# A graph attention kernel: the second step of an elu moves from VectorE to ScalarE

## The chip, the core and the metric

The kernel runs on one core of a Trainium2 chip. A core has five engines, each with its own queue of instructions that it works off in order: TensorE (PE in the profile; PEld is its weight load), VectorE (DVE), ScalarE (ACT), GpSimd (POOL) and SyncE (SP, which only issues transfers here). Engines wait for one another, and for their own earlier writes, on semaphores. The metric is the time of one execution on the device in microseconds (us), as the median of several runs. Before the change it is 2089.36 us, from three runs between 2084.59 and 2095.63 us.

## The reference, cut to what matters

Two graph layers over 50000 nodes with 128 features and 12500 edges, each followed by a residual and a layer norm. The first layer is itself two attention layers; the first of these has 8 heads of 64 features, and its output goes through an elu:

```
h = x @ W                                    # per head: 128 -> 64
score = (h @ a[:f])[src] + (h @ a[f:])[dst]
edge_e = exp(-leaky_relu(score, 0.2))
rowsum = segment_sum(edge_e, src)
msg = segment_sum(edge_e[:, None] * h[dst], src)
h_prime = msg / (rowsum[:, None] + 1e-16)
x_ = elu(h_prime)                            # 8 heads side by side: 512 features
```

elu(h) is h where h is positive and exp(h) - 1 elsewhere. Written without a choice it is max(h, 0) + (min(exp(h), 1) - 1), and this is also max(h, 0) - relu(1 - exp(h)).

## The kernel before, in words

The kernel sorts the edges by their source into 100 columns of 128 (one edge on each partition), and works them off in 25 turns of four columns (`U = 4`, `TURNS = 25`). Its stages are, in order: sorting; the first attention layer (turns of four columns, some 312 to 935 us of the span); the second attention layer; the message layer over the edges; and a two-layer network over all nodes. Nodes without edges take another path, in chunks of 512 rows: residual, elu and layer norm, and three such chunks are done beside each turn of the first attention layer.

The order of work is written out by hand, engine by engine, as one function `layer1(turn, k, use)` in each engine's block. Every engine goes through its list in this order, and waits on counted semaphores. For column j of a turn the steps are:

- TensorE multiplies the gathered x by all heads (`heads`, L1432) and VectorE multiplies by the edge's weight (`message`, L1029).
- TensorE sums edges of one source over the partitions (`add_up`, L1442 and L1443), carrying the last column's sum along; ScalarE copies the sum out of PSUM (`copy_agg`, L1692).
- VectorE adds 1e-16 to the weights' sum, takes the reciprocal and multiplies (`mean`, L1035, L1037, L1039). This gives `hp`, 128x512.
- ScalarE takes the exponential of `hp` into `hex_` (`exp_h`, L1697).
- VectorE takes the elu together in two operations (`elu`): min with 1 and minus 1 in place (L1045), then, once its own write has landed (`helu_half`), max of `hp` with 0 plus that (L1047).
- TensorE transposes the result (`turn_xx`, L1450), ScalarE copies it out (`copy_xx`, L1701), TensorE multiplies by the next layer's weights (`project`, L1457), and ScalarE copies the product into `g2s` (`copy_g2`, L1707 and L1708), from where GpSimd scatters it to memory (L721).

`hp` and `hex_` have two buffers each, by the parity of j.

Between these steps stand, on ScalarE, the exponential of a chunk's residual (`a_exp_of`, L1616), the four norm operations of a chunk (`a_norm_of`, L1627), the copy of transposed x for the next turn (`copy_xt`, L1682), small copies of index slots (L1671, L1674), and the exponential of the next turn's scores (`exp_scores`, L1687). On VectorE stand a chunk's residual sum in two operations (`a_sum_of`, L925 and L927; the first reads the exponential of L1616), its statistics (L932, L939), the leaky relu of the next turn's scores (`scores_of`, L1053 and L1055) and the comparison of keys (`same_keys`, L1023 and L1024). On TensorE the scores of the next turn (L1426) wait for a copy L1708 of this one, because they share a bank of PSUM.

In ScalarE's list each `exp_h` has work of other steps behind it: the first stands ahead of a residual's exponential and a copy of the sum, the second ahead of a copy of x, slot copies, `copy_g2` and a residual's exponential, the third ahead of a residual's exponential, a copy of the sum and `copy_g2`, the fourth ahead of the score exponentials, a chunk's norms and `copy_xx`.

Of the kernel before, what the change touches and what calls it, by code (L numbers as in the profile page):

```python
# [9 lines left out]
ACT = mybir.ActivationFunctionType  # L10
# [4 lines left out]
def build_gnn(nc, x, src, dst, edge_attr, W1g, a1g, W2g, a2g, W1m, b1m, W2m, b2m, epsm, out):  # L15
# [5 lines left out]
    U = 4  # L21
# [24 lines left out]
    with ctx:  # L46
        def sb(name, shape, dt=F32):
            return ctx.enter_context(nc.sbuf_tensor(name, shape, dt))
# [4 lines left out]
        def sem(name):  # L53
            return ctx.enter_context(nc.semaphore(name))
# [27 lines left out]
        ones = sb("ones", [128, 512])  # L82
# [160 lines left out]
        hp = hid_room[:, 0]  # L243
        hex_ = hid_room[:, 1]
# [21 lines left out]
        rsum_ready = sem("rsum_ready")  # L266
        hp_ready = sem("hp_ready")
        hex_ready = sem("hex_ready")
        helu_half = sem("helu_half")
        helu_ready = sem("helu_ready")  # L270
        xx_psum = sem("xx_psum")
        xx_ready = sem("xx_ready")
# [587 lines left out]
        def _(dve):  # L860
            v = nc.vector
# [180 lines left out]

            def elu(turn, j):
                dve.wait_ge(hex_ready, turn * U + (j + 1))
                v.tensor_scalar(hex_[:, j % 2], hex_[:, j % 2], 1.0, -1.0, ALU.min, ALU.add).then_inc(helu_half, 1)  # L1045
                dve.wait_ge(helu_half, turn * U + (j + 1))
                v.scalar_tensor_tensor(hex_[:, j % 2], hp[:, j % 2], 0.0, hex_[:, j % 2], ALU.max, ALU.add).then_inc(helu_ready, 1)  # L1047

            def scores_of(turn):
                dve.wait_ge(scores_psum, turn + 1)  # L1050
# [19 lines left out]
            def layer1(turn, k, use):  # L1070
# [16 lines left out]
                a_bias_of(turn + (TURNS + 1), w, slice(0, chunks_of(turn)))  # L1087
                message(turn, 2)
                elu(turn, 0)
                sums(0)  # L1090
                mean(turn, 1)
                parts(0)
                message(turn, 3)
                elu(turn, 1)
                moments(0)
                sums(1)
                mean(turn, 2)
                parts(1)
                elu(turn, 2)
                moments(1)  # L1100
                sums(2)
# [486 lines left out]
        def _(act):  # L1588
            a = nc.scalar
# [104 lines left out]

            def exp_h(turn, j):
                act.wait_ge(hp_ready, turn * U + (j + 1))
                a.activation(hex_[:, j % 2], hp[:, j % 2], ACT.Exp).then_inc(hex_ready, 1)  # L1697

            def copy_xx(turn, j):
                act.wait_ge(xx_psum, turn * U + (j + 1))  # L1700
# [19 lines left out]
            def layer1(turn, k, use):  # L1720
# [13 lines left out]
                if more:  # L1734
                    copy_xt(turn + 1, 0)
                exp_h(turn, 0)
                exps(0)
                copy_agg(turn, 1)
                exp_scores(turn, 3)
                copy_xx(turn, 0)  # L1740
                norms(0)
                exp_h(turn, 1)
                if more:
                    copy_xt(turn + 1, 1)
# [6 lines left out]
                copy_xx(turn, 1)  # L1751
                norms(1)
                exp_h(turn, 2)
                exps(2)
                copy_agg(turn, 3)
# [160 lines left out]
```

## Time and profile before

| what | value |
|---|---|
| median of three runs | 2089.36 us |
| profiled execution | 2094.37 us |
| its span, first to last instruction | 2092.5 us |
| PE busy | 1422.8 us, 68% |
| DVE busy | 1489.5 us, 71% |
| ACT busy | 1105.8 us, 53% |
| POOL busy | 1151.3 us, 55% |
| mean granted TensorE clock | 0.797 |

The span runs from the first to the last instruction of one execution that the hardware profiler recorded. Busy shares are means over all stages, and say little on one of them; the engines of the first attention layer are best read from its own stretch. The granted clock is TensorE's: 1.00 is 2.4 GHz and 0.50 is 1.2 GHz, its two levels, and a value between is a mean over time.

### The profile page before, as it was taken

The numbers are of one execution on the slowest core, as the hardware profiler recorded it, in microseconds if no ns is written. First come the engines' busy times: TensorE is split into PE (matmuls) and PEld (weight loads), VectorE is DVE, ScalarE is ACT, GpSimd is POOL, SyncE is SP. The second block draws the span as 40 slices with busy tenths as digits, with TensorE's granted clock in tenths as the row PEclk, the third lists the DMA queues.
The fourth block names the chain that finished last, engine by engine and source line by source line (L and its number), as shares of the span: only waits on it lengthen the run. The fifth ranks groups of instructions, "written<-read, shape, count | busy, mean of one in ns | idle before, by whom it ended". The sixth has DMA issues, their size and how long they took to land.

```text
span 2092.5 us, 35467 instructions
## 1 busy us (share of the span) xinstructions
PE 1422.8 (68%) x8172; PEld 1108.1 (53%) x8172; DVE 1489.5 (71%) x4938; ACT 1105.8 (53%) x3023; POOL 1151.3 (55%) x1076
## 2 busy tenths in 40 slices
PE   7666648888888888875555514443333379999998
PEld 3554436666666666664434314443333357777776
DVE  8999957877877878755556555555555448888887
ACT  0788826666666656652333321111111149999998
POOL 2466664444554545327777767777777733333332
PEclk9668759999999989895555555566666689999999
DMA  4588833333333333301111113333333445565563
GB/s 121 196 301 306 307 115 101 99 99 104 106 105 107 101 100 107 95 32 43 45 45 44 45 48 59 60 59 60 59 60 59 77 127 198 200 204 196 197 203 128
DMA packets 134719, 246.68 MB, mean 118 GB/s; under 512 B 33639, under 2 KB 47721, under 8 KB 131734
## 3 DMA queue, kind: packets, MB, share of 16 engines
q1 hardware_dynamic: 94678, 195.17, 27.1%
q0 software_dynamic: 40000, 51.04, 12.1%
q8 instruction: 15, 0.25, 0.1%
q14 instruction: 26, 0.21, 0.0%
HBM read 118.15 MB, written 123.17 MB: 115 GB/s over the span
## 4 chain that ended last, share of the span: by engine, by line
PE 36%; issue 20%; DVE 19%; POOL 14%; ACT 6%; DMA 3%; DVEq 1%; POOLq 0%; ACTq 0%; SPq 0%
PE pb L1571 8%; PE pb L1564 8%; POOL x_tab L768 4%; PE pb L1545 4%; POOL xs_room L811 4%; PE pb L1432 3%; POOL agg_tab L825 3%; DVE a_stat L932 3%; PE pb L1457 3%; PE pb L1557 2%; POOL g L758 2%; DVE ar L925 2%; PE pb L1450 2%; ACT ar L1627 1%; PE pb L1442 1%
## 5 line engine op out<-in xcount | busy, mean ns | idle before, releaser
L711 POOL DMA_INDIRECT xin<-in_x_dram,slots_a x200 | 208.7, 1044 | 268.9 <-issue 232.0
L1545 PE MATMUL pb<-hot,same 128*128 128x128 f32 x800 | 151.4, 376 | 284.9 <-DVE hot L1281 252.9
L1545 PEld LDWEIGHTS pb<-hot,same 128*128 128x128 f32 x800 | 146.9, 288 | 289.1 <-issue 289.1
L811 POOL DMA_INDIRECT xs_room<-x_tab,slots_d x200 | 196.3, 982 | 63.0 <-issue 61.2
L1571 PE MATMUL pb<-w2m,hid_room 128*128 128x128 f32 x1568 | 191.2, 275 | 0.8 <-DVE ar L1317 0.8
L1564 PE MATMUL pb<-agg,w1m 128*128 128x512 f32 x392 | 186.3, 598 | 1.5 <-ACT agg L1855 1.5
L1571 PEld LDWEIGHTS pb<-w2m,hid_room 128*128 128x128 f32 x1568 | 182.9, 192 | 1.5 <-DVE ar L1317 1.0
L825 POOL DMA_INDIRECT agg_tab<-xs_room,e_rows x100 | 157.8, 1578 | 38.6 <-issue 29.9
L1843 ACT COPY xs_room<-pb 128x512 f32<-128x512 f32 x25 | 14.7, 586 | 308.8 <-PE pb L1545 308.8
L1627 ACT ACTIVATE ar<-ar,a_bias,a_rstd 128x128 f32<-128x128 f32 x392 | 160.7, 482 | 0.2 <-DVE a_bias L944 0.2
L1872 ACT ACTIVATE xin<-ar,post_bias,post_rstd 128x128 f32<-128x128 f32 x392 | 160.1, 479 | 0.0
L1457 PEld LDWEIGHTS pb<-w2g,xx_t 128*128 128x128 f32 x800 | 103.8, 195 | 98.4 <-issue 91.0
L1457 PE MATMUL pb<-w2g,xx_t 128*128 128x130 f32 x800 | 113.3, 285 | 62.1 <-issue 51.8
L1860 ACT ACTIVATE hid_room<-pb,b 128x512 f32<-128x512 f32 x196 | 134.5, 686 | 24.2 <-PE pb L1564 24.2
L680 POOL DMA_INDIRECT meta_tab<-row_stage,move_idx x100 | 101.6, 1016 | 80.6 <-DVE move_idx L977 57.7
L721 POOL DMA_INDIRECT g_tab<-g2s,slots_c x100 | 100.2, 1002 | 82.6 <-ACT g2s L1708 50.6
L854 POOL TENSOR_TENSOR ax<-ax,b 128x512 f32<-128x512 f32 x50 | 64.4, 1290 | 133.1 <-DVE agg L1304 133.1
L854 POOL TENSOR_TENSOR ae<-ae,b 128x512 f32<-128x512 f32 x48 | 60.9, 1269 | 129.1 <-DVE agg L1304 129.1
L768 POOL DMA_INDIRECT x_tab<-x1s,slots_c x100 | 110.0, 1100 | 37.8 <-issue 29.7
L1442 PE MATMUL pb<-msg,same 128*128 128x260 f32 x400 | 127.0, 400 | 0.0
L758 POOL DMA_INDIRECT g<-g_tab,slots_b x100 | 106.4, 1064 | 36.6 <-issue 33.0
L1443 PE MATMUL pb<-agg,carry 128*128 128x260 f32 x400 | 122.9, 389 | 0.0
(227 smaller groups left out, 3896.7 us busy)
## 6 DMA issues: line engine op xcount, KB each, us to landing
g_tab<-same SPq DMA_DIRECT2D x23, 1105.0 KB, 4.3
agg_tab<-same SPq DMA_DIRECT2D x29, 872.0 KB
ax<-in_x_dram SPq DMA_DIRECT2D x98, 256.0 KB, 3.7
x_tab<-ar SPq DMA_DIRECT2D x98, 256.0 KB, 2.1
ar<-agg_tab SPq DMA_DIRECT2D x98, 256.0 KB, 2.9
out_dram<-xin SPq DMA_DIRECT2D x98, 256.0 KB, 2.4
ax<-x_tab SPq DMA_DIRECT2D x50, 256.0 KB, 2.7
ae<-x_tab SPq DMA_DIRECT2D x48, 256.0 KB, 2.7
```

The costliest lines, as they stand in the source:

```text
L711: gp.indirect_dma_start(out=rows[:, k, j], out_offset=None, in_=x, in_offset=bass.IndirectOffsetOnAxis(ap=slots_a[:, k, j, c:c + 1], axis= ...
L758: gp.indirect_dma_start(out=g[:, k, j], out_offset=None, in_=g2_tab, in_offset=bass.IndirectOffsetOnAxis(ap=slots_b[:, k, j:j + 1], axis=0 ...
L768: gp.indirect_dma_start(out=x1_tab, out_offset=bass.IndirectOffsetOnAxis(ap=slots_c[:, w, j:j + 1], axis=0), in_=x1s[:, w, j], in_offset=N ...
L811: gp.indirect_dma_start(out=rows[:, k, j], out_offset=None, in_=x1_tab, in_offset=bass.IndirectOffsetOnAxis(ap=slots_d[:, k, j, c:c + 1], ...
L825: gp.indirect_dma_start(out=agg_tab, out_offset=bass.IndirectOffsetOnAxis(ap=e_rows[:, k, j:j + 1], axis=0), in_=e_sum[:, k, j], in_offset ...
L1442: te.matmul(o, same[:, j], halves(msg[:, j % 2])[:, side], start=True, stop=False)
L1457: last = te.matmul(pb[3][0:P, 0:D + 2], xx_t[:, c], w2g[:, c], start=(c == 0), stop=(c == C2 - 1))
L1545: last = te.matmul(pb[k][0:P, j * D:(j + 1) * D], same4[:, k, i, j * P:(j + 1) * P], msg2[:, 0, i, 0:D], start=(i == 0), stop=(i == U - 1))
L1564: te.matmul(pb[5 + c][:, 0:G], w1m[:, c], hin_t, start=True, stop=True).then_inc(hid_psum, 1)
L1571: last = te.matmul(pb[7][0:P, j * D:(j + 1) * D], hid[:, k % 2, c, j * P:(j + 1) * P], w2m[:, c], start=(c == 0), stop=(c == 1))
L1627: last = a.activation(ar[:, w, i, j], ar[:, w, i, j], ACT.Identity, bias=a_bias[:, w, i, j:j + 1], scale=a_rstd[:, w, i, j:j + 1])
L1872: last = a.activation(outb[:, k, j], post_sum[:, k, j], ACT.Identity, bias=post_bias[:, k, j:j + 1], scale=post_rstd[:, k, j:j + 1])
```

## The change

VectorE's first elu operation, L1045, and its semaphore go. ScalarE, behind its exponential and a wait for that exponential's own write (`hexp_done`), computes relu(1 - exp(h)) in place, with a scale of -1 and a column of ones as bias. VectorE's remaining operation subtracts where it added. `hex_ready`, for which VectorE waits, is now raised by ScalarE's second operation. Nothing else is changed: each engine's list keeps its order.

```
-                v.tensor_scalar(hex_[:, j % 2], hex_[:, j % 2], 1.0, -1.0, ALU.min, ALU.add).then_inc(helu_half, 1)
-                dve.wait_ge(helu_half, turn * U + (j + 1))
-                v.scalar_tensor_tensor(hex_[:, j % 2], hp[:, j % 2], 0.0, hex_[:, j % 2], ALU.max, ALU.add).then_inc(helu_ready, 1)
+                v.scalar_tensor_tensor(hex_[:, j % 2], hp[:, j % 2], 0.0, hex_[:, j % 2], ALU.max, ALU.subtract).then_inc(helu_ready, 1)
...
-                a.activation(hex_[:, j % 2], hp[:, j % 2], ACT.Exp).then_inc(hex_ready, 1)
+                a.activation(hex_[:, j % 2], hp[:, j % 2], ACT.Exp).then_inc(hexp_done, 1)
+                act.wait_ge(hexp_done, turn * U + (j + 1))
+                a.activation(hex_[:, j % 2], hex_[:, j % 2], ACT.Relu, bias=ones[:, 0:1], scale=-1.0).then_inc(hex_ready, 1)
```

## Rows read from the trace of the kernel before

**Rows 1.** The page's first line.

```profile
span 2092.5 us, 35467 instructions
```

**Rows 2.** Busy time by stretch: 23 turns, a slowed turn, an undisturbed turn.

```profile
core 0: us, PE busy (x) PEld busy (x) DVE busy (x) ACT busy (x) POOL busy (x), PEclk, DMA share, GB/s
314.17:895.66 581.49, 493.33 (x2761) 379.09 (x2760) 454.99 (x1359) 374.61 (x1126) 275.85 (x268) 0.94 0.33 101
640.63:666.77 26.14, 21.72 (x122) 16.65 (x121) 19.76 (x59) 16.30 (x50) 12.43 (x12) 0.93 0.31 99
691.24:715.69 24.45, 20.04 (x122) 15.69 (x121) 19.76 (x59) 16.29 (x50) 12.43 (x12) 1.00 0.34 106
```

**Rows 3.** Waits of DVE and ACT, 330 to 925: total us, times, longest.

```profile
DVE rsum L1035 <- ACT agg L1692: 60.6, 25, 3.4
DVE msg L1029 <- PE pb L1432: 42.1, 24, 3.1
DVE hid_room L1045 <- ACT hid_room L1697: 19.6, 25, 2.1
...
ACT hid_room L1697 <- DVE hid_room L1039: 62.1, 24, 2.8
```

**Rows 4.** Timeline, 690 to 716: start, length, operation, idle before and its releaser.

```profile
691.24 0.63 ACT L1697 ACTIVATE hid_room<-hid_room 128x512 f32<-128x512 f32 x1
...
691.90 0.43 DVE L1045 TENSOR_SCALAR hid_room<-hid_room 128x512 f32<-128x512 f32 x1 [0.70 <-ACT hid_room L1697]
692.36 0.69 DVE L1047 SCALAR_TENSOR_TENSOR hid_room<-hid_room 128x512 f32<-128x512 f32 x1
...
695.84 0.62 ACT L1697 ACTIVATE hid_room<-hid_room 128x512 f32<-128x512 f32 x1
...
696.72 0.41 DVE L1045 TENSOR_SCALAR hid_room<-hid_room 128x512 f32<-128x512 f32 x1
...
697.17 0.69 DVE L1047 SCALAR_TENSOR_TENSOR hid_room<-hid_room 128x512 f32<-128x512 f32 x1
697.23 0.64 ACT L1616 ACTIVATE ae<-ax 128x512 f32<-128x512 f32 x1
...
698.06 0.69 DVE L925 SCALAR_TENSOR_TENSOR ar<-ae,ax 128x512 f32<-128x512 f32 x1
...
699.84 0.69 DVE L1039 TENSOR_TENSOR hid_room<-agg,rsum 128x512 f32<-128x512 f32 x1
...
700.64 0.61 ACT L1697 ACTIVATE hid_room<-hid_room 128x512 f32<-128x512 f32 x1
...
701.16 0.62 ACT L1616 ACTIVATE ae<-ax 128x512 f32<-128x512 f32 x1
701.28 0.54 DVE L1045 TENSOR_SCALAR hid_room<-hid_room 128x512 f32<-128x512 f32 x1
...
701.86 0.75 DVE L1047 SCALAR_TENSOR_TENSOR hid_room<-hid_room 128x512 f32<-128x512 f32 x1
...
702.25 0.28 ACT L1708 COPY g2s<-pb 128x130 f32<-128x130 f32 x1
...
702.66 1.95 PE L1426 MATMUL pb<-wa,xt 128*128 128x8 f32 x16 [0.77 <-ACT g2s L1708]
...
705.29 0.63 ACT L1697 ACTIVATE hid_room<-hid_room 128x512 f32<-128x512 f32 x1 [2.76 <-DVE hid_room L1039]
...
706.38 0.31 ACT L1687 ACTIVATE msg<-lr 128x8 f32<-128x8 f32 x2 [0.47 <-DVE lr L1055]
...
708.80 1.13 PE L1457 MATMUL pb<-w2g,xx_t 128*128 128x130 f32 x8 [2.84 <-issue]
...
715.69 0.63 ACT L1697 ACTIVATE hid_room<-hid_room 128x512 f32<-128x512 f32 x1
```

**Rows 5.** Groups by line and shape, 330 to 925: busy us, mean ns, idle before.

```profile
L1045 DVE TENSOR_SCALAR hid_room<-hid_room 128x512 f32<-128x512 f32 x94 | 41.5, 441 | 19.6 <-ACT hid_room L1697 19.6
...
L1616 ACT ACTIVATE ae<-ax 128x512 f32<-128x512 f32 x67 | 41.9, 625 | 0.0
...
L1687 ACT ACTIVATE msg<-lr 128x8 f32<-128x8 f32 x94 | 17.8, 212 | 10.6 <-DVE lr L1055 10.6
```

**Rows 6.** Groups by line and shape of ACT, 100 to 285: the Relu of the sort.

```profile
L1642 ACT ACTIVATE hot<-apart,ones 128x196 bf16<-128x196 bf16 x79 | 36.2, 458 | 2.6
```

**Rows 7.** The page's groups, all of the span: the Relu of the last network.

```profile
L1860 ACT ACTIVATE hid_room<-pb,b 128x512 f32<-128x512 f32 x196 | 134.5, 686 | 24.2 <-PE pb L1564 24.2
```

More of the change, by code:

```diff
@@ L268, in build_gnn @@
         hex_ready = sem("hex_ready")
-        helu_half = sem("helu_half")
+        hexp_done = sem("hexp_done")
         helu_ready = sem("helu_ready")
```

## The prediction

> **What bounds the kernel now.** I read the page first for the span: 2092.5 us [rows 1]; the profiled execution took 2094.37 us, 1.9 us more than its span and 5.0 us above the median of the three timed runs (2089.36). The change sits in the first attention layer alone. The view of stretches shows that layer as 23 full turns in 581.49 us [rows 2]. In none of its rows is one engine full: in the turn from 691.24 to 715.69 (24.45 us) PE is busy 20.04, DVE 19.76, ACT 16.29 us. So a turn is a chain that passes from engine to engine, and what matters is where each engine waits. The view of waits says it for DVE: 60.6 us for ScalarE's copy of the aggregate, 42.1 us for the head matmul, 19.6 us for the exponential (L1045, 25 times: once a turn); ACT waits 62.1 us, 24 times, for the mean (L1039) [rows 3]. Read in order, the timeline gives a turn's chain: the first exponential at 691.24; DVE almost without a gap through four rows; lr and the score exponential at 706.38; four norms and a copy on ACT; the projection matmul at 708.80, for which PE had been idle 2.84 us; then PE, and the next turn's first exponential at 715.69 [rows 4]. Of each elu only j=0 waits on its exponential; for j=1, 2, 3 VectorE arrives later than ScalarE.
>
> The turn from 640.63 to 666.77 is 26.14 us, with the granted clock at 0.93 instead of 1.00 [rows 2]. So 23 turns at 24.45 would be 562.35 us, and the clock costs the rest, 19.1 us, or 11.3 turns' worth at 1.69 us.
>
> **What is removed.** L1045, 0.441 us [rows 5]. From its start to L1047's is 0.46, 0.45 (696.72 to 697.17) and 0.58 us in the first three elus [rows 4], so up to some 1.8 us of VectorE's time a turn.
>
> **What is added.** One Relu on ScalarE, 128x512 f32 from SBUF to SBUF, its bias a column of ones. No row of before has this form. The nearest rows: Exp of the same shape without a bias column, 0.625 us [rows 5]; Relu with that bias column over 196 columns, 0.458 us [rows 6]; Relu with a bias column over 512 from PSUM, 0.686 us [rows 7]. Per column ScalarE takes (0.625 - 0.212) / 504 = 0.82 ns, from the exponentials of 512 and of 8 columns [rows 5]; 0.458 plus 316 such columns is 0.717 us. Bounds 0.62 and 0.72; I take 0.70, between the two rows that have the bias column. The wait for the exponential's own write adds about 0.03: in the small pair L1045 and L1047 the second starts 0.03 us after the first ends [rows 4]. A ScalarE operation that waits for nothing starts some 0.09 us before its predecessor ends (exponential at 700.64, 0.61 long, the next at 701.16 [rows 4]). So one Relu holds up ScalarE's queue by 0.65 + 0.61 - 0.52 = 0.74 us, and the elu's chain turns from exponential + 0.46 into exponential + 0.03 + 0.70 + 0.04, 0.28 us longer.
>
> The Trainium skill, "ScalarE: Activation LUTs", section "What ACT_TABLE_LOAD costs", puts an activation with a pointer bias at about 280 ns + 0.833 ns a column. Worked out from that page, an estimate, this is 707 ns for the Relu; for 196 columns it is 443 ns, against 458 in the trace [rows 6]. The same walk would come to 0.03 us a turn more by it.
>
> **One turn, walked.** Offsets from 691.24; before, then after. All starts are from [rows 4].
> - elu 0: the last operation 1.12, now 0.66 + 0.70 + 0.04 = 1.40: +0.28. VectorE waited here already, so nothing absorbs it. The mean of row 1 and the second exponential go +0.28: 4.60 to 4.88.
> - elu 1: Relu from 5.53 to 6.23, the last operation 6.27 instead of 5.93: +0.34; the 0.45 saved goes into a new wait.
> - Behind this Relu stand on ScalarE a copy of x, two slot copies and the g2 copies, and then the residual's exponential L1616: 5.99 plus 0.28 plus 0.74 is 7.01. VectorE's sum L925 needs it and starts at 7.69 instead of 6.82: +0.87. This is a new wait, of L925 on L1616; behind it stand the mean of row 2 (8.60 to 9.47) and everything else of VectorE.
> - elu 2: its exponential waits for that mean, 9.40 to 10.20; Relu 10.85 to 11.55; the last operation 11.59 instead of 10.62: +0.97. The third mean and its exponential (14.05 to 15.02) carry the same +0.97, as that exponential waited for the mean already.
> - Scores: two Relus late, the copy L1708 ends at 12.84 instead of 11.29; PE's score matmuls (1.95) end at 14.9, before VectorE's need at 15.7. Hidden, with 0.8 us left.
> - elu 3: VectorE gains back part, but ScalarE has its fourth Relu (15.68 to 16.38) ahead of the score exponential: 15.14 to 16.29, +1.15. The norms, the copy, the projection (17.56 to 18.71) and the rest of the chain to the next turn follow: 24.45 becomes 25.60.
>
> So +1.15 us a turn; with a Relu of 0.62 it is four times 0.08 less, +0.83. DMAs and GpSimd's gathers are issued by nothing in this walk and are later with the turn. 23 turns: 26.5 us. The last two turns have few residual sums left and wait at each elu (the 25th of VectorE's waits is there); eight elus at 0.28 are 2 us. Together +28 us; +21 with the short Relu.
>
> **The clock** comes on top. A turn's PE idle is now 24.45 - 20.04 = 4.41 us, 18%; it would be 5.56 of 25.60, 22%. The one wait of 2.84 us shrinks (the score matmuls move late by 1.5, the projection by 1.15) while the wait ahead of the score matmuls, 0.77, grows by half a microsecond. More idle time ought to mean more turns with a lowered clock, not fewer; I take 16 turns' worth instead of 11.3, 8 us. Bounds: no such turn, 28 - 19 = +9; all 23, 23 x 1.69 - 19.1 = 20 more, +48.
>
> **Forecast**: +36 us on the profiled execution, 2130; on the median, 2089.4 + 36 = 2125 us. Chance 0.62.
>
> **Rivals.**
> - Every turn falls to the lower clock: a longer turn could settle on always meeting it. For it: the slowed turn comes again and again though its work is the same. Against: 11.3 turns' worth of 23 now, and the long wait gets shorter. +48, 2138 us, chance 0.20.
> - No turn falls: the idle time is spread over more and shorter waits. +9, 2098 us, chance 0.08.
> - VectorE is the bound and ScalarE's idle time (24.45 - 16.29 = 8.2 us a turn) takes the Relus. Then elus 1, 2 and 3 gain 0.45 each and elu 0 loses 0.28: -1.07 a turn, 23 turns, -25 us: 2065. For it: VectorE works nearly without a gap from 692 to 709. It decides at L925: if the residual's exponential were ready before VectorE gets there with 1 us to spare, the Relu ahead of it would cost nothing. Against: it starts at 697.23 and ends 0.19 us ahead of the sum at 698.06 [rows 4]. Chance 0.05. The Trainium skill, "VectorE: DVE Perf Modes", "Rules for kernel authors", advises for chained VectorE operations to minimize their count, not the semaphores; by that rule the removed operation is what counts. The trace agrees with its second half: the wait between the two is 0.03 us [rows 4].
> - Both cancel: the waits of rows 3 that are for PE absorb what ScalarE adds. Against: those waits lie after the score exponential, on the chain itself. 2089 us, chance 0.05.
>
> **How the numbers follow.** Slower by over 0.5% (10.4 us; about what a measurement of this kernel can tell from no change) are the forecast and the first rival: 0.82. Within it: +9 and no change, 0.13. Faster: 0.05. The range takes in no slowed turn with a Relu of 0.70 (2098) and all slowed with one of 0.72 (2140) and 2 us more each way for the runs' spread: 2096 to 2144. Short of it lie 0.10.
>
> **What would show it.** L1045 gone; a Relu of about 0.70 us, 100 times, on ScalarE; undisturbed turns of 25.6 us; VectorE waiting 75 times or more for that Relu and about 0.4 us a turn in L925 for L1616; VectorE's busy time 44 us less, ScalarE's 70 more. Wrong would be: a turn of under 25 us at full clock (then ScalarE's slack was larger), a Relu far from 0.70, or a clock that falls in quite another number of turns.

## The result, and the profile after

The changed kernel takes 2143.28 us (median of four runs, 2140.42 to 2145.65) against 2088.78 us: a ratio of 1.0253, 95% interval 1.0235 to 1.0271. It is slower by 54.5 us. (The kernel before ran once more beside it, so its median is now that of four runs.) In the two profiled executions the spans differ by 2140.9 - 2092.5 = 48.4 us.

The page of the changed kernel: span, then busy time, share and instructions of each engine.

```profile
span 2140.9 us, 35467 instructions
PE 1434.5 (67%) x8172; PEld 1113.7 (52%) x8172; DVE 1450.2 (68%) x4838; ACT 1173.0 (55%) x3123; POOL 1175.9 (55%) x1076
```

VectorE has 100 instructions and 39 us less, ScalarE 100 more and 67 us more. The exchange is made as described, and the kernel is slower by it.

Busy time by stretch of the changed kernel: 23 turns of the first attention layer, one of them, and 4 us inside it (the columns are those of [rows 2]).

```profile
312.18:940.12 627.94, 505.02 (x2762) 383.16 (x2761) 420.52 (x1267) 436.40 (x1218) 301.50 (x269) 0.94 0.31 94
694.54:721.85 27.31, 21.96 (x122) 16.63 (x121) 18.18 (x55) 18.98 (x54) 13.63 (x12) 0.94 0.33 95
714.00:718.00 4.00, 4.00 (x14) 2.64 (x13) 0.69 (x1) 0.92 (x3) 3.09 (x4) 0.57 0.84 236
```

23 turns took 627.94 instead of 581.49 us [rows 2]: 46.5 of the 48.4 us. (The stage begins 2.0 us earlier, and its last two turns and all that follows take 3.9 us more. In the nine profiles of this case the stage begins anywhere from 309.78 to 314.39 us, so the 2.0 us are not put down to the change.) A turn is now 27.3 us nearly each time, not 24.45 us with some of 26.1 between. In each, TensorE's granted clock is at its lower level for a few us behind the third projection.

Waits of VectorE in the changed kernel, 330 to 925: total us, times, longest. Its remaining elu operation is now L1045, the Relu L1697, the residual's exponential L1614.

```profile
DVE rsum L1035 <- ACT agg L1690: 69.2, 22, 3.2
DVE msg L1029 <- PE pb L1430: 54.4, 22, 2.5
DVE hid_room L1045 <- ACT hid_room L1697: 54.3, 66, 1.5
DVE ar L925 <- ACT ae L1614: 9.6, 22, 0.4
```

Against [rows 3], the wait at the elu rises from 19.6 to 54.3 us and from one to three times a turn, and a wait of the residual sum on its exponential is new, 0.44 us a turn. VectorE gave up one operation and waits for ScalarE instead.

The added Relu among ScalarE's groups, 330 to 925: busy us, mean ns, idle before.

```profile
L1697 ACT ACTIVATE hid_room<-hid_room,ones 128x512 f32<-128x512 f32 x87 | 62.8, 722 | 2.8
```

The timeline of the changed kernel in the turn that starts at 694.54 (columns as in [rows 4]).

```profile
694.54 0.63 ACT L1695 ACTIVATE hid_room<-hid_room 128x512 f32<-128x512 f32 x1
...
695.21 0.72 ACT L1697 ACTIVATE hid_room<-hid_room,ones 128x512 f32<-128x512 f32 x1
...
695.96 0.69 DVE L1045 SCALAR_TENSOR_TENSOR hid_room<-hid_room 128x512 f32<-128x512 f32 x1 [1.44 <-ACT hid_room L1697]
...
699.43 0.62 ACT L1695 ACTIVATE hid_room<-hid_room 128x512 f32<-128x512 f32 x1
...
700.84 0.69 DVE L1045 SCALAR_TENSOR_TENSOR hid_room<-hid_room 128x512 f32<-128x512 f32 x1 [0.42 <-ACT hid_room L1697]
...
701.59 0.65 ACT L1614 ACTIVATE ae<-ax 128x512 f32<-128x512 f32 x1
...
702.27 0.69 DVE L925 SCALAR_TENSOR_TENSOR ar<-ae,ax 128x512 f32<-128x512 f32 x1 [0.45 <-ACT ae L1614]
...
706.22 0.69 DVE L1045 SCALAR_TENSOR_TENSOR hid_room<-hid_room 128x512 f32<-128x512 f32 x1 [0.67 <-ACT hid_room L1697]
...
707.61 1.95 PE L1424 MATMUL pb<-wa,xt 128*128 128x8 f32 x16 [1.35 <-ACT g2s L1708]
...
709.59 0.63 ACT L1695 ACTIVATE hid_room<-hid_room 128x512 f32<-128x512 f32 x1 [2.11 <-DVE hid_room L1039]
...
709.88 1.02 PE L1430 MATMUL pb<-w1g,xt 128*128 128x512 f32 x2
...
710.88 0.29 ACT L1685 ACTIVATE msg<-lr 128x8 f32<-128x8 f32 x2
...
713.28 1.13 PE L1455 MATMUL pb<-w2g,xx_t 128*128 128x130 f32 x8 [2.38 <-issue]
...
714.25 1.70 PE L1430 MATMUL pb<-w1g,xt 128*128 128x512 f32 x2
...
721.85 0.63 ACT L1695 ACTIVATE hid_room<-hid_room 128x512 f32<-128x512 f32 x1
```

Read the offsets from 694.54: the last elu operation at 1.42, the residual's exponential at 7.05, the sum at 7.73, the score exponential at 16.34, the third projection at 18.74, each within 0.1 us of the walk's 1.40, 7.01, 7.69, 16.29 and 18.71. From there before took 24.45 - 17.56 = 6.89 us to the next turn; here it is 8.57. The head matmul behind the projection shows why: 1.70 us at 714.25, inside the stretch with the clock at 0.57, where the same operation took 1.02 us at full clock in the same turn (at 709.88 and again at 719.88).

### The profile page after: what moved, and what is told of

Same layout as the page of the kernel before. It is cut to its first block, busy times and chain, and to the rows that moved or that the text cites. A ratio compares the mean times of both kernels' runs of the same rounds, so it can differ in the third digit from the quotient of the medians.

```text
span 2140.9 us, 35467 instructions
## 1 busy us (share of the span) xinstructions
PE 1434.5 (67%) x8172; PEld 1113.7 (52%) x8172; DVE 1450.2 (68%) x4838; ACT 1173.0 (55%) x3123; POOL 1175.9 (55%) x1076
## 4 chain that ended last, share of the span: by engine, by line
PE 40%; issue 18%; POOL 15%; ACT 12%; DVE 10%; DMA 3%; DVEq 1%; ACTq 0%; POOLq 0%; SPq 0%
PE pb L1569 8%; PE pb L1562 8%; POOL xs_room L811 5%; POOL x_tab L768 4%; PE pb L1430 4%; POOL agg_tab L825 4%; PE pb L1455 3%; PE pb L1543 3%; PE pb L1440 3%; ACT ar L1625 3%; PE pb L1424 2%; PE pb L1448 2%; PE pb L1441 2%; PE pb L1555 2%; POOL g L758 2%
## 5 line engine op out<-in xcount | busy, mean ns | idle before, releaser
L711 POOL DMA_INDIRECT xin<-in_x_dram,slots_a x200 | 233.2, 1166 | 288.9 <-issue 262.7
L1860 ACT ACTIVATE hid_room<-pb,b 128x512 f32<-128x512 f32 x196 | 134.5, 686 | 23.9 <-PE pb L1562 23.8
L1440 PE MATMUL pb<-msg,same 128*128 128x260 f32 x400 | 133.1, 417 | 15.5 <-ACT agg L1690 15.4
```

What stands on the lines that cost most here:

```text
L711: gp.indirect_dma_start(out=rows[:, k, j], out_offset=None, in_=x, in_offset=bass.IndirectOffsetOnAxis(ap=slots_a[:, k, j, c:c + 1], axis= ...
L1440: te.matmul(o, same[:, j], halves(msg[:, j % 2])[:, side], start=True, stop=False)
```

## The experiments

Two theories stand against each other. *The chain*: the turn is one chain through all engines, ScalarE's list is a part of it, and each Relu costs what it puts on it; the clock then adds its own share. *VectorE is the bound*: the removed operation counts, and something else made the kernel slow. Beside them the question is whether the clock's share is separate from the chain's at all, or the turn is simply held at 27.3 us.

One row of each profile, an undisturbed turn at full clock, carries most verdicts; it is shown behind each (columns as in [rows 2], the first number behind the stretch is its length). The clock's share of an experiment is the time of its 23 turns less 23 times that length.

**The Relu left out.** The elu is unfinished here: VectorE subtracts the bare exponential.

```
-                a.activation(hex_[:, j % 2], hp[:, j % 2], ACT.Exp).then_inc(hexp_done, 1)
-                act.wait_ge(hexp_done, turn * U + (j + 1))
-                a.activation(hex_[:, j % 2], hex_[:, j % 2], ACT.Relu, bias=ones[:, 0:1], scale=-1.0).then_inc(hex_ready, 1)
+                a.activation(hex_[:, j % 2], hp[:, j % 2], ACT.Exp).then_inc(hex_ready, 1)
```

> This kernel leaves the Relu out (VectorE subtracts the bare exponential), so only the removed VectorE operation is left of the change. Walk theory (a turn is a chain through all engines): elu 0 ends 0.45 us earlier, elus 1 and 2 a little over that in VectorE's list, but ScalarE's list keeps its pace, and the turn at full clock falls from 24.45 to 23.8 us, -0.65 a turn, -15 us in 23 turns; the clock may add or take away up to 20 us by the number of turns in which it falls. VectorE-bound theory: all four savings count, 4 x 0.45 = 1.8 us a turn, 22.65 us at full clock.

Measured: 2059.56 us, ratio 0.9863 (0.9841 to 0.9885).

```profile
309.86:859.48 549.62, 473.88 (x2762) 371.94 (x2761) 416.26 (x1267) 374.64 (x1127) 303.25 (x271) 0.96 0.35 108
429.51:453.15 23.64, 19.87 (x122) 15.78 (x121) 18.17 (x56) 16.30 (x51) 13.60 (x13) 1.00 0.34 110
```

23.64 us: -0.81 a turn, 0.16 more than the walk gave and far from the 1.8 us of a VectorE-bound turn; the clock's share of its 23 turns is 5.9 us. So VectorE's removed operation has some value, under half of what it took.

**Half a Relu.** The other half of the columns stays unfinished.

```
-                a.activation(hex_[:, j % 2], hex_[:, j % 2], ACT.Relu, bias=ones[:, 0:1], scale=-1.0).then_inc(hex_ready, 1)
+                a.activation(hex_[:, j % 2, 0:256], hex_[:, j % 2, 0:256], ACT.Relu, bias=ones[:, 0:1], scale=-1.0).then_inc(hex_ready, 1)
```

> The Relu covers 256 of the 512 columns (the other half of the elu is left unfinished), so it should take 0.51 instead of 0.72 us. Walk theory: four Relus stand one behind the other on the turn's chain, so 4 x 0.21 = 0.84 us less: turns that the lower clock leaves alone at 24.8 to 24.9 us; a turn with the lower clock 1.7 us more (26.5). Rival, that the turn is held at 27.3 us by the clock's own rhythm whatever the chain's length: 27.3 again. Rival, that the price is the mere presence of a second ScalarE operation (its wait and its start): 25.5 to 25.7 us at full clock, nearly as with the whole Relu.

Measured: 2107.04 us, ratio 1.0086 (1.0067 to 1.0106); the Relu took 0.508 us.

```profile
309.78:903.42 593.64, 486.87 (x2762) 375.00 (x2761) 418.43 (x1267) 417.21 (x1219) 299.22 (x271) 0.95 0.33 100
387.89:412.69 24.80, 20.13 (x122) 15.68 (x121) 18.24 (x56) 18.14 (x54) 13.41 (x12) 1.00 0.34 103
```

24.80 us, as the chain has it; slowed turns are 26.5 us and some a little longer. The turn is not held at 27.3, the mere presence of a second operation (25.5 us or more) is not the price either, and the price goes with the Relu's length: 0.214 us less of it, four times, against a turn 0.84 us shorter than the changed kernel's at full clock (25.64, two experiments on).

**TensorE's idle time filled, in the kernel before and in the changed one.**

```
                     heads(turn + 1, 0)
+                    for _ in range(2):
+                        te.matmul(pb[1][0:P, 0:G], ident[:], later[:], start=True, stop=True)
                     pe.wait_ge(lr_ready, turn + 3)
```

> The kernel before, with two matmuls that no one reads (128x512 f32, into a bank that is free there, 1.7 us together) in PE's idle time ahead of the third projection. Clock theory: the lowered clock follows from PE's idle time there; filled, every turn runs at the granted clock 1.00 in 24.45 us, 23 turns lose the 19.1 us that the clock took: about 2070 us. Rival, that the clock falls for another reason, or in the other idle times of the turn: the same turns are slowed, 2089 us, or a little over by what the added matmuls delay.

Measured: 2077.52 us, ratio 0.9946 (0.9926 to 0.9967).

> The changed kernel with the same two matmuls in the same place. Clock theory: all 23 turns at full clock; the walk then gives the turn as 24.45 + 1.18 = 25.6 to 25.7 us instead of 27.3, 38 us less than the changed kernel, 2105 us. That leaves +35 us against the filled kernel before, 1.2 us a turn and some 6 us in the ends: the chain's share alone. Rival, that the whole step from 24.45 to 27.3 is ScalarE's: the turn stays at 27.3 us, 2143 us.

Measured: 2117.23 us, ratio 1.0135 (1.0113 to 1.0157). First the two rows of the filled kernel before, then those of the filled changed one.

```profile
314.39:880.22 565.83, 514.69 (x2854) 385.86 (x2853) 454.77 (x1359) 374.43 (x1126) 277.16 (x268) 0.97 0.34 104
364.03:388.48 24.45, 21.75 (x126) 16.45 (x125) 19.75 (x59) 16.29 (x50) 12.43 (x12) 1.00 0.34 106
```

```profile
313.56:916.61 603.05, 529.15 (x2853) 391.10 (x2852) 422.10 (x1267) 436.41 (x1218) 299.15 (x268) 0.95 0.32 97
498.62:524.26 25.64, 22.00 (x126) 16.46 (x125) 18.35 (x56) 18.99 (x55) 13.63 (x12) 1.00 0.31 101
```

At full clock the added matmuls leave the chain as it is (24.45, as before), and the changed kernel now shows its own turn at full clock, 25.64 us: +1.19. The walk had 25.60. Against 23 such turns (589.7 us), the clock took 627.94 - 589.7 = 38.2 us in the changed kernel, and 603.05 - 589.7 = 13.3 us with the filling; in the kernel before 19.1, and 3.5 with it.

With TensorE's idle time ahead of the third projection filled, the lowered clock no longer falls behind that projection, but for the first turn of the changed kernel (28.07 us). It still falls earlier, some 14 to 20 us from the turn's start: in 10 of 23 turns of the kernel before, which take 24.8 us, and in 14 of the changed one, which take 26.43 us. There the added matmuls are themselves slowed (2.48 us at 620.10 in the changed kernel, against 1.88 at full clock) and hold the projection up. So filling that idle time removed most of the loss, not all of it, and much of what is left is the filling's own. The medians came out 7.5 and 12.2 us above what was expected. In the changed kernel that is the 13.3 us. In the kernel before 3.5 us of it are the clock; the rest is an error of the expectation, which took the 19.1 us of an execution 5 us above the median from the median.

**A Relu for which nothing waits.** The kernel before, with the same operation on other data behind each exponential.

```
                 a.activation(hex_[:, j % 2], hp[:, j % 2], ACT.Exp).then_inc(hex_ready, 1)
+                act.wait_ge(hex_ready, turn * U + (j + 1))
+                a.activation(hex2[:].rearrange(flat), later[:], ACT.Relu, bias=ones[:, 0:1], scale=-1.0)
```

> The kernel before, whole, with an added Relu of the same size behind each exponential on ScalarE (with the same wait for the exponential's write) that reads a constant and writes a buffer unused in this layer; nothing waits for it. So ScalarE's queue is delayed as in the change, VectorE keeps both operations, and no elu waits for a Relu. Walk theory: what stands behind the Relus on ScalarE's list is late, the residual's exponential by one Relu and the score exponential by 0.4 to 0.5 us: 24.9 us a turn at full clock, +0.5 a turn. Rival, that the queue is not the price but the elu's own longer chain: 24.45. Rival, that ScalarE's time counts in full: 4 x 0.74 = 3.0 more, 27.4 us at full clock.

Measured: 2130.56 us, ratio 1.0192 (1.0170 to 1.0214).

```profile
313.25:927.72 614.47, 504.42 (x2762) 386.63 (x2761) 455.42 (x1359) 436.46 (x1220) 295.51 (x269) 0.91 0.32 96
473.89:498.96 25.07, 20.07 (x122) 15.70 (x121) 19.77 (x59) 18.99 (x55) 13.37 (x12) 1.00 0.34 104
```

25.07 us: +0.62 a turn from the queue alone, 0.1 to 0.2 more than the walk gave. The rival with four full Relus is out, and so is the one by which only the elu's own chain counts. ScalarE's list and the elu's longer chain thus share the 1.19 us about evenly. The second part is the difference, 0.57 us, net of VectorE's saving, and was not measured by itself. Its 23 turns lost 37.9 us to the clock, as much as the changed kernel's.

**The copy ahead of the norms.** On ScalarE's list, before and after the change alike:

```
+                copy_xx(turn, 2)
                 if more:
                     exp_scores(turn + 1, 0)
                     exp_scores(turn + 1, 1)
                 norms(2)
-                copy_xx(turn, 2)
                 copy_g2(turn, 2, w)
```

> The kernel before, with ScalarE's copy of the third transposed row moved ahead of the score exponentials and the chunk's four norms (1.63 us) that stood in front of it. Walk theory: these norms are a link of the chain between the score exponential and the third projection; without them PE's wait of 2.84 us shrinks to about 1 and the turn at full clock falls from 24.45 to about 23.0 us, 33 us in 23 turns, 2056 us and less where the clock falls less often. Rival, VectorE-bound: VectorE's order is unchanged, so at most a few tenths of a us a turn, 2080 us or more.

Measured: 2043.95 us, ratio 0.9778 (0.9762 to 0.9795).

```profile
313.36:847.66 534.30, 483.02 (x2762) 375.65 (x2761) 453.23 (x1359) 373.29 (x1128) 278.49 (x269) 0.96 0.36 110
382.86:406.00 23.14, 20.28 (x122) 15.72 (x121) 19.68 (x59) 16.16 (x50) 12.43 (x12) 1.00 0.36 112
```

One moved line beats both kernels by 47 and 99 us: 23.14 us a turn, 30 us in 23 turns, and the clock's share falls from 19.1 to 2.1 us. VectorE's list was not touched, so VectorE was not the bound. The lowered clock still falls in 12 of the 23 turns, but only one of them is more than 0.2 us longer than 23.14 (24.72 us).

> The changed kernel with the same move. Walk theory: the copy now stands right behind the fourth Relu, the score exponential and the norms are off the link to the third projection; a turn at full clock of 23.9 to 24.0 us instead of 25.6, and still 0.9 us over the kernel before with the same move. Rival, that the added Relu cost only because it stood ahead of the score exponential, the norms and this copy: then both orders give the same turn, 23.0 us.

Measured: 2091.95 us in the median of ten runs, 2065.48 to 2098.60; ratio 0.9971 (0.9932 to 1.0009), taken without the longest of them.

```profile
310.87:883.71 572.84, 499.41 (x2762) 387.35 (x2761) 422.02 (x1267) 436.57 (x1220) 302.75 (x270) 0.93 0.34 103
461.52:485.42 23.90, 20.28 (x122) 15.70 (x121) 18.37 (x56) 18.87 (x55) 13.64 (x13) 1.00 0.35 109
```

23.90 us, as the walk had it. In the better order too the change costs 0.76 us a turn; the rival that only the place ahead of the norms was dear falls. Of the 42.5 us between the spans of this kernel and the last one, 23 turns of chain make 17.5, the clock 21.0 (23.1 against 2.1), and 4.0 lie outside these turns.

## Why the prediction was right or wrong, point by point

- **What bounds.** A chain through all engines, with no engine full: held. Taking VectorE's operation off alone gained 0.81 of some 1.8 us a turn; moving one ScalarE copy gained 1.31. For chained VectorE operations the Trainium skill, "VectorE: DVE Perf Modes", "Rules for kernel authors", advises to minimize their count; here that gain of 0.81 us is what the smaller count was worth, before the price of the Relu.
- **The Relu's price.** 0.70 us taken, 0.722 measured, just over the upper bound of 0.72: the estimate from the 196 columns of [rows 6] and the slope of [rows 5] (0.717) was nearer than the value taken. The estimate worked out from the Trainium skill, "ScalarE: Activation LUTs", section "What ACT_TABLE_LOAD costs", was 0.707 us; the trace is 0.015 us above it.
- **The walk.** +1.15 forecast, +1.19 measured at full clock, with each station within 0.1 us, the new wait of the residual sum (0.44 us a turn) included. It held for the half Relu (24.80) and for the moved copy in the changed kernel (23.90). For the moved copy in the kernel before (23.14, forecast about 23.0), the Relu left out and the Relu without a reader it was 0.14, 0.16 and 0.17 us off, not all to one side, and which link it misses there was not followed up. Its agreement to 0.04 us includes a little luck: with the measured Relu the same walk comes to 25.69. (Its phrase "exponential + 0.46" leaves out the 0.03 us before VectorE starts; the 0.28 us that it draws from the walk is right.)
- **What was hidden.** The score matmuls end at 15.0 by the trace and are needed at 15.7: hidden, as said.
- **The clock.** Here a step failed. Taken were 16 turns' worth, 8 us more than before; all 23 turns were slowed, which is 38.2 - 19.1 = 19.1 us more. The direction was right, the size was off by more than half, and by the prediction's own sign (a clock that falls in quite another number of turns) this part was wrong. The first rival (every turn falls, +48 us, given a chance of 0.20) is what the profile shows: +48.4 us between the spans. The step that misled is the argument that the long wait gets shorter (2.84 to 2.38 us, as it did) and that this weighs against a slowed turn.
- **The signs.** VectorE waited for the Relu 76 times in the whole span, against 75 or more forecast. Its busy time fell by 39 us and not by 44; ScalarE's rose by 67 and not by 70.
- **The sum.** 27.4 us of chain and 19.1 us of clock in 23 turns, -2.0 in the stage ahead and +3.9 behind, make the 48.4 us; the forecast had 26.5, 8, nothing and 2. The medians lie 54.5 us apart because the profiled execution of before was 5.6 us above its median, and that of after 0.5 us below.
- **The range, and luck.** The forecast was 2125 us, and 2143.28 was measured, 18 us more and under 1 us inside the stated end of 2144. That end does not follow from its working: 2140 and 2 us for the spread make 2142, and the result lies above it. That the range holds the result is luck; the chain was right, the clock's term was too small.

How much the clock takes goes with TensorE's idle time in an undisturbed turn, but not by that alone. Idle time is the turn less PE's busy time of the rows above; the changed kernel's is worked out from the 25.64 us of its filled version and the half Relu's 20.13 us busy.

| kernel | turn at full clock, us | PE idle in it, us | lost to the clock in 23 turns, us |
|---|---|---|---|
| before, idle time filled | 24.45 | 2.70 | 3.5 |
| before, copy first | 23.14 | 2.86 | 2.1 |
| changed, copy first | 23.90 | 3.62 | 23.1 |
| changed, idle time filled | 25.64 | 3.64 | 13.3 |
| Relu left out | 23.64 | 3.77 | 5.9 |
| before | 24.45 | 4.41 | 19.1 |
| half a Relu | 24.80 | 4.67 | 23.2 |
| Relu without a reader | 25.07 | 5.00 | 37.9 |
| changed | 25.64 | 5.51 | 38.2 |

Three kernels with nearly the same idle time lose 6, 13 and 23 us (the 13 in part by the added matmuls). Part of the reason the trace of before shows: it matters where in the turn the lowered clock falls. Two stretches of it, in the turn from 640.63 (26.14 us) and in the next, from 666.77 (24.47 us); the columns are those of [rows 2].

```profile
660.00:664.00 4.00, 4.00 (x14) 2.94 (x14) 0.69 (x1) 0.59 (x1) 2.61 (x3) 0.65 0.58 188
680.00:684.00 4.00, 2.93 (x8) 1.35 (x7) 3.90 (x16) 2.70 (x8) 3.24 (x3) 0.59 0.20 51
```

The first lies behind the third projection, where TensorE is busy throughout, and the turn is 1.7 us longer. The second lies ahead of it, where TensorE was busy 2.93 of 4 us, and the turn is as long as an undisturbed one. Of the 23 turns of the kernel before, 17 have a stretch of lowered clock: seven have it only ahead of the projection and take 24.44 to 24.47 us, and ten have it behind or across the projection and take 25.96 to 27.4 us. In all 23 turns of the changed kernel it falls behind the projection. Why it falls at the one place or the other was not separated and stays open.

## What to carry to other kernels

Where no engine is full, ask of an operation not which engine has more free time but what stands behind it on the receiving engine's list: ScalarE was idle a third of the turn, and four Relus still cost more than four VectorE operations saved. Walk one turn, engine by engine, from the timeline's rows; that gave this change's turn at full clock to 0.04 us, and it also finds the copy that waits behind work nobody needs yet. Price TensorE's clock as a term of its own with wide bounds: here it took 19.1 us more beside the chain's 27.4 us, and what a lowered stretch costs depends on whether it falls where the chain runs through TensorE.

## What the runs showed of the hardware that was not expected

The lowered clock can take every turn of a regular loop. In the changed kernel 21 of the first 22 turns are 27.29 to 27.31 us long, each with the lower clock some 20 to 24 us from its start; in the kernel before, whose turn is 1.19 us shorter at full clock, it falls in 17 of 23 turns and lengthens ten. The same kind of stretch costs 1.7 us behind the third projection and nothing ahead of it (the two rows above). And one program's executions can differ with it: nine of the ten runs of the changed kernel with the copy first lie from 2065.48 us, with a mean granted clock of 0.815, to 2094.59 us, with 0.793. In its profile five undisturbed turns in a row (23.9 us) stand among pairs of 26.3 and 24.7 us.
